# Graph layer on one core: each sorted tile gathers its own last slot on 32, 64 or 96 partitions, where pairs of tiles shared a full one

## The chip, the cores and the metric

One core of a Trainium2 chip runs the whole kernel. The metric is the device time of one launch in microseconds. The engines are PE (TensorE), DVE (VectorE), ACT (ScalarE), POOL (GpSimd) and SP (SyncE); POOL issues the gathers.

## The reference

For each of 8 graphs with 1024 nodes and 128 features, every node takes its first 25 neighbours (those of lowest number, which is what top_k over negative numbers gives), the maximum over their features, and a linear layer on its own features beside that maximum; then relu, a residual and a layer norm. B, N, C and S are 8, 1024, 128 and 25 here.

```python
def reference(x, adj, W, b):                      # adj: 8 x 1024 x 1024
    mask = adj != 0
    vals, idx = top_k(where(mask, -arange(N), -inf), 25)
    feats = where(vals > -inf, x[idx], -inf)      # gather of rows
    agg = feats.max(axis=2)
    agg = where(mask.sum(-1) <= 25, maximum(agg, 0), agg)
    out = relu(concat([x, agg]) @ W + b)
    return layernorm(x + out)
```

## The kernel before, in words

The adjacency is random, with some nodes of high degree and many of low degree. For each graph the kernel finds the degree of every node and sorts the nodes by it, highest first. The sorted nodes make 8 tiles of 128, one node to a partition. Tile 0 holds the nodes of highest degree, tile 7 those of lowest, so that the later tiles need fewer neighbour slots. `SLOTS` is 14, 7, 5, 4, 3, 3, 2, 1 for tiles 0 to 7 (tile 0 has its 25 neighbours folded over the partitions, since only its first nodes need the last slots).

- **Index.** PE packs the adjacency into bits and brings them into sorted order; DVE finds each sorted node's neighbours with 8-maximum instructions and writes their numbers as `near`, then as `index` (`make_index`, `to_index`, L905). `share` (L901) copies the last column of three tiles into the column of another tile.
- **Gathers.** POOL goes through the tiles in `GATHER_ORDER` = 0, 1, 2, 3, 5, 6, 7, 4 and issues for each slot one indirect DMA (`gather`, L337): for each partition one row of 128 floats from HBM into `rows`. Before a tile's gathers it waits that the tile's buffers are free (`s_free`) and, once for each graph, for the index (`s_index`). The graphs follow one another: POOL issues all gathers of graph n+1 behind those of graph n.
- **Reduction.** DVE takes the maximum over a tile's slots when `s_rows[t]` says that all its rows have landed (`reduce_head` for tile 0, `reduce_tiles` for the others; the reductions have line L736, the maxima with a last slot L1016, the copies for tiles of one slot L1007 and L1011). While POOL gathers for one graph, DVE sorts the next ones and finishes the one before.
- **Back to the order of the nodes.** The aggregate is split into three bf16 parts (ACT L592 and L597, DVE L1045 and L1051), and PE multiplies them with the transposed permutation (L465), then with the weights (L481, L487); DVE and ACT do the layer norm (L1059 to L1076, L620, L627).
- **The last graph** has nothing beside it. Its tiles are finished in four groups, `LAST` = [0], [1, 2, 3], [5, 6, 7], [4], so that PE multiplies the parts of one group while the next one lands.

What the change touches is the last slot of tiles 1, 2, 3, 5, 6 and 7. By their rank only the first 32, 64, 96, 32, 64 and 96 of the 128 nodes of these tiles can have that many neighbours. In the kernel before, two such tiles share one slot of 128 partitions: 32 partitions for tile 1 beside 96 for tile 3, 64 for tile 2 beside 64 for tile 6, 32 for tile 5 beside 96 for tile 7. `LAST_SLOT` says for each tile in which tile's slot its last one lies and on which partitions; `ROTATE` turns the order of the nodes within a tile, so that its first nodes sit on those partitions. With this a graph has 36 gathers of 128 rows: 14, 6, 5, 4, 2, 1, 1, 3 in `GATHER_ORDER`.

Of the kernel before, what the change touches and what calls it, by code (L numbers as in the profile page):

```python
# [7 lines left out]
ALU = mybir.AluOpType  # L8
# [8 lines left out]
P = 128  # L17
B, N, C = 8, 1024, 128
S = 25
T = N // P  # L20
# [23 lines left out]
SLOTS = [FULL + N_HALF + N_QUARTER, 7, 5, 4, 3, 3, 2, 1]  # L44


LAST_SLOT = {1: (3, 3, 96, 128), 2: (2, 4, 64, 128), 3: (3, 3, 0, 96),
             5: (7, 0, 96, 128), 6: (2, 4, 0, 64), 7: (7, 0, 0, 96)}

ROTATE = [(P - a) % P for a in (LAST_SLOT[t][2] if t in LAST_SLOT else 0 for t in range(T))]  # L50
GATHERS = [SLOTS[t] - (t in LAST_SLOT and LAST_SLOT[t][0] != t) for t in range(T)]
FIRST = [sum(GATHERS[:t]) for t in range(T + 1)]
LIMIT = [2.0 * N] * CLS
LIMIT[FULL], LIMIT[FULL + 1], LIMIT[FULL + HALF] = 3 * P // 4, P // 2, P // 4
for _t in range(1, T):
    LIMIT[SLOTS[_t]] = min(LIMIT[SLOTS[_t]], _t * P)
    if _t in LAST_SLOT:
        _a, _b = LAST_SLOT[_t][2:]
        LIMIT[SLOTS[_t] - 1] = min(LIMIT[SLOTS[_t] - 1], _t * P + _b - _a)

V0 = 32
V1 = 8
# [31 lines left out]
def column(t, k):  # L94

    return V0 + V1 * (t - 1) + k
# [26 lines left out]
def constants():  # L123

    c = np.zeros((P, NCONST), np.float32)
    p = np.arange(P)

    def put(name, a):
        c[:, CONST[name][0]:CONST[name][1]] = a

    pack = np.zeros((P, PK), np.float32)
    pack[p, p // BITS] = 2.0 ** (p % BITS)
    pack[:, GB] = 1.0
    put("pack", pack)
    put("before", p[:, None] < p[None, :])
    put("ident", p[:, None] == p[None, :])
    put("base", (G - np.arange(G)) * 2.0 ** BITS)
    put("classes", np.arange(CLS))
    put("limit", np.array(LIMIT))
    put("bit", np.arange(BITS))  # L140
    put("power", 2.0 ** np.arange(BITS))
    put("offset", np.arange(B) * TABLE)

    node = np.stack([P * t + (p + ROTATE[t]) % P for t in range(T)], axis=1)
    put("node", node)
    put("minus_node", -node)
    return c


def gnn_kernel(nc, x, x_t, table, adj_t, w, bias, const, out):  # L150
    with ExitStack() as ctx:
        def sb(name, shape, dt):
            return ctx.enter_context(nc.sbuf_tensor(name, shape, dt))
# [4 lines left out]
        def sem(name):  # L158
            return ctx.enter_context(nc.semaphore(name))
# [3 lines left out]
        count_i = sb("count_i", [P, N], I32)  # L163
# [3 lines left out]
        base = sb("base", [P, G], BF16)  # L167
# [38 lines left out]
        near = sb("near", [P, NV + NF], F32)  # L206
        index = sb("index", [P, 2, NV + NF], U32)
        rows = sb("rows", [P, FIRST[T], C], F32)
        head = sb("head", [P, 7, C], F32)
        agg = sb("agg", [P, T, C], F32)  # L210
# [51 lines left out]
        s_rows = [sem(f"rows_gathered_{t}") for t in range(T)]  # L262
# [71 lines left out]
        @block.gpsimd  # L334
        def _(pool):
            def gather(dst, idx, done):
                pool.indirect_dma_start(dst, None, table, bass.IndirectOffsetOnAxis(ap=idx, axis=0)).then_inc(done, 16)  # L337

            def spare(n):

                flag = pool.value_load(spare_flag[0:1, bass.ds(n, 1)], min_val=0, max_val=CLS)
                with pool.If(flag > 0):
                    with pool.Fori(0, T):
                        pool.wait_ge(s_spidx, 1)
                        pool.sem_clear(s_spidx)
                        for k in range(S):
                            if k % SPARE == 0 and k > 0:
                                pool.wait_ge(s_spfree, 1)
                                pool.sem_clear(s_spfree)
                            gather(sp_rows[:, k % SPARE, :], sp_index[:, k:k + 1], s_sprows)  # L350

            def gathers(n, side):
                first = isinstance(n, int) and n == 0
                pool.wait_ge(s_index, 1 if first else 3 * n + 3)
                spare(n)
                for t in GATHER_ORDER:
                    if not isinstance(n, int) or n > 0:
                        pool.wait_ge(s_free[t], 1)
                        pool.sem_clear(s_free[t])
                    if first and t == 1:  # L360
                        pool.wait_ge(s_index, 3)
                    columns = (list(range(FULL)) + list(range(FOLD, FOLD + NF)) if t == 0 else
                               [column(t, k) for k in range(GATHERS[t])])
                    for k, col in enumerate(columns):
                        if first and t == 0 and k == FULL:
                            pool.wait_ge(s_index, 2)
                        gather(rows[:, FIRST[t] + k, :], index[:, side, col:col + 1], s_rows[t])


            for t in range(T):  # L370
                for a, b, node in ((0, P - ROTATE[t], P * t + ROTATE[t]), (P - ROTATE[t], P, P * t)):
                    if a < b:
                        ins = pool.iota(count_i[:, P * t + a:P * t + b], [[1, b - a]], base=node, channel_multiplier=0)
            ins.then_inc(s_count, 1)
            gathers(0, 0)
            gathers(1, 1)
            with pool.Fori(1, B // 2) as pair:
                gathers(2 * pair, 0)
                gathers(2 * pair + 1, 1)
# [320 lines left out]
        def _(v):  # L700
# [34 lines left out]
            def reduce_slots(dst, src):  # L735
                return v.tensor_reduce(dst, src.rearrange("p k c -> p c k"), AX.X, ALU.max)  # L736
# [155 lines left out]
                    step(v.tensor_copy(near[s * h:(s + 1) * h, c0:c0 + k], near[0:h, a + i:a + QUARTER:4]))  # L892
                step(v.tensor_copy(near[THIRD, c1 - 1:c1], near[THIRD, FULL:FULL + 1]))

            def share(step):

                step.settle(step.done - 1)
                for t, (host, slot, a, b) in LAST_SLOT.items():
                    if host != t:
                        to, own = column(host, slot), column(t, SLOTS[t] - 1)  # L900
                        step(v.tensor_copy(near[a:b, to:to + 1], near[a:b, own:own + 1]))  # L901

            def to_index(n, side, a, b):

                return v.tensor_scalar(index[:, side, a:b], near[:, a:b], const_of("offset")[:, bass.ds(n, 1)], None, ALU.add)  # L905
# [6 lines left out]
            def make_index(step, n, side):  # L912

                head_nodes(step, nodes_of)
                fold(step)
                share(step)
                step.settle()
                to_index(n, side, 0, NV + NF).then_inc(s_index, 3)
                spare(n, side)
                v.sem_inc(s_extract, 1)  # L920
# [24 lines left out]
            def first_other_index(step):  # L945
                v.wait_ge(s_keys, 3)
                other_groups(step)
                expand(step, 0, GROUP[0])
                for work in nodes_of:
                    step(work())  # L950
                step.settle()
                share(step)
                step.settle()
                to_index(0, 0, V0, NV).then_inc(s_index, 1)
                spare(0, 0)
                v.sem_inc(s_extract, 1)
# [39 lines left out]

            def reduce_tiles(step, n, tiles):

                made = {}
                for t in tiles:  # L1000
                    v.wait_ge(s_rows[t], 16 * GATHERS[t] * (n + 1))
                    whole = SLOTS[t] - (t in LAST_SLOT)
                    src = rows[:, FIRST[t]:FIRST[t] + whole, :]
                    if whole > 1:
                        made[t] = step(reduce_slots(agg[:, t, :], src))
                    elif whole == 1:
                        made[t] = step(v.tensor_copy(agg[:, t, :], src[:, 0, :]))  # L1007
                    else:

                        a, b = LAST_SLOT[t][2:]  # L1010
                        step(v.tensor_copy(agg[a:b, t, :], rows[a:b, FIRST[t], :]))  # L1011
                        step(v.memset(agg[b:P, t, :], 0.0))
                for t, (host, slot, a, b) in LAST_SLOT.items():
                    if max(t, host) in tiles and SLOTS[t] > 1:
                        step.settle(made.get(t))
                        step(v.tensor_tensor(agg[a:b, t, :], agg[a:b, t, :], rows[a:b, FIRST[host] + slot, :], ALU.max))  # L1016

            def free_rows(step, tiles):

# [111 lines left out]
            step = Steps()  # L1131
# [10 lines left out]
            with v.Fori(1, B // 2 - 1) as pair:  # L1142
                step = Steps()
# [3 lines left out]
            step = Steps()  # L1147
# [3 lines left out]
            for g, tiles in enumerate(LAST):  # L1151
                a, b = tiles[0], tiles[-1] + 1
# [12 lines left out]
            for t in range(T // 2, T):  # L1165
                ins = v.tensor_scalar(y[:, t, :], z[:, t, :], inv_std[:, t:t + 1], shift[:, t:t + 1], ALU.mult, ALU.add)
# [29 lines left out]
```

## Time and profile before

| what | us |
|---|---|
| median of the runs | 436.81 (2 runs: 436.68 and 436.93) |
| span of the profiled execution, first to last instruction | 434.6 |
| between the span and the median of the runs | 2.2 |
| POOL busy in the span | 301.1 |
| DVE busy in the span | 330.8 |

The span runs from the first to the last instruction of one execution; a run's time has a little more around it. A busy share is an average over the whole span. A group of instructions has a line of the kernel, an engine, an operation, what is written from what, a count, its busy time and the mean of one. POOL's rows for a gather show what the engine itself spends on it; the data land later.

### The profile page before, as it was taken

Reading aid. Unit: us, or ns where it says so; the run is one execution under the profiler, and the core shown is the slowest. Engines: PE = TensorE matmul, PEld = TensorE weight load, DVE = VectorE, ACT = ScalarE, POOL = GpSimd, SP = SyncE. Lnnn points to the kernel's source line nnn. Section 1 sums busy time; section 2 is a strip of 40 time slices with the busy share of each in tenths; the row PEclk is TensorE's granted clock in tenths of the full one; section 3 lists DMA queues with packets and bytes.
Section 4 is the critical chain, followed back from the end, with each engine's and each line's share of the span. In section 5 each row is a group of like instructions: output and inputs, shape, how many; then the busy total and the mean of one; then the engine's idle time right before and its main releaser. Section 6 shows DMA issues by size and latency. Waiting matters only on the chain.

```text
span 434.6 us, 7474 instructions
## 1 busy us (share of the span) xinstructions
PE 274.9 (63%) x2480; PEld 186.9 (43%) x2488; DVE 330.8 (76%) x1061; ACT 225.1 (52%) x292; POOL 301.1 (69%) x304
## 2 busy tenths in 40 slices
PE   0574741899929982559809983599910954192981
PEld 0374541675816572334805563355800432042431
DVE  3598988899998987389968989499928893409745
ACT  1492689538954896049942896259614100410232
POOL 1017877777777777877777777777777777777720
PEclk9988775688975997559965998559975875588597
DMA  8989392186239623864238613142252315231321
GB/s 309 409 322 308 104 375 58 50 320 203 57 99 373 200 57 100 308 191 123 58 98 336 238 55 97 49 137 52 53 150 58 94 48 151 59 88 48 109 69 48
DMA packets 36312, 65.86 MB, mean 152 GB/s; under 512 B 5681, under 2 KB 22449, under 8 KB 36274
## 3 DMA queue, kind: packets, MB, share of 16 engines
q1 hardware_dynamic: 18994, 42.34, 27.1%
q0 software_dynamic: 9216, 18.89, 16.2%
q10 hardware_dynamic: 8064, 4.19, 3.3%
q8 instruction: 15, 0.25, 0.2%
q14 instruction: 23, 0.19, 0.1%
HBM read 61.20 MB, written 4.19 MB: 150 GB/s over the span
## 4 chain that ended last, share of the span: by engine, by line
POOL 49%; DVE 22%; issue 16%; DMA 5%; PE 4%; POOLq 1%; ACT 1%; DVEq 1%; another core or an unknown queue 1%; SPq 0%
POOL rows L337 49%; DVE perm L854 3%; DMA raw<-in_adj_t 3%; DMA rows<-in_table,index 2%; PE bank L465 2%; DVE agg L736 2%; DVE mask L820 2%; DVE tops L871 1%; DVE head L736 1%; DVE near L744 1%; DVE found L746 1%; DVE keys_left L746 1%; DVE tops L744 1%; DVE agg L1016 1%
## 5 line engine op out<-in xcount | busy, mean ns | idle before, releaser
L337 POOL DMA_INDIRECT rows<-in_table,index x288 | 299.2, 1039 | 114.7 <-issue 99.2
L465 PE MATMUL bank<-perm_t,part 128*128 128x512 bf16 x376 | 89.0, 399 | 36.8 <-DVE part L1051 35.5
L465 PEld LDWEIGHTS bank<-perm_t,part 128*128 128x128 bf16 x384 | 38.6, 102 | 85.4 <-issue 46.4
L438 PE MATMUL bank<-bits,perm 128*128 128x128 bf16 x512 | 62.6, 228 | 2.6 <-DVE perm L854 2.6
L439 PE MATMUL bank<-high,perm 128*128 128x128 bf16 x512 | 62.5, 224 | 0.0
L606 ACT ACTIVATE distance<-rank_row,cst 128x1024 f16<-128x1024 f16 x48 | 54.6, 1138 | 3.0 <-ACT y L627 3.0
L736 DVE TENSOR_REDUCE agg<-rows 128x128 f32<-128x384 f32 (+3 forms) x40 | 31.4, 810 | 32.5 <-DMA rows<-in_table,index 32.3
L438 PEld LDWEIGHTS bank<-bits,perm 128*128 128x128 bf16 x512 | 51.4, 100 | 4.8 <-issue 2.9
L439 PEld LDWEIGHTS bank<-high,perm 128*128 128x128 bf16 x512 | 51.5, 101 | 0.1
L610 ACT ACTIVATE perm_t<-distance 128x1024 bf16<-128x1024 f16 x48 | 50.7, 1057 | 1.5
L394 PE MATMUL bank<-pack,mask 128*128 128x17 bf16 x512 | 16.5, 174 | 51.4 <-DVE mask L820 51.4
L479 PE MATMUL bank<-bias_row,ones_row 1*128 1x512 f32 x32 | 29.9, 1031 | 26.0 <-DVE z L1059 12.9
L592 ACT CAST part<-agg 128x1024 bf16<-128x1024 f32 (+2 forms) x11 | 8.9, 812 | 57.3 <-DVEq L1036 57.3
L394 PEld LDWEIGHTS bank<-pack,mask 128*128 128x128 bf16 x512 | 14.9, 101 | 53.0 <-DVE mask L820 44.3
L481 PEld LDWEIGHTS bank<-w_self,xt_in 128*128 128x128 f32 x128 | 26.1, 302 | 21.8 <-issue 21.8
L620 ACT ACTIVATE std<-mean_var,eps 128x4 f32<-128x4 f32 x16 | 4.8, 301 | 52.4 <-DVE mean_var L1067 52.4
L820 DVE TENSOR_SCALAR mask<-raw 128x2048 bf16<-128x2048 int32 x21 | 24.9, 1230 | 7.5 <-issue 3.7
L481 PE MATMUL bank<-w_self,xt_in 128*128 128x128 f32 x128 | 30.5, 412 | 0.0
L854 DVE TENSOR_SCALAR perm<-count,rank 128x1024 bf16<-128x1024 f16 (+2 forms) x72 | 27.4, 453 | 0.0
L627 ACT ACTIVATE y<-z,shift,inv_std 128x128 f32<-128x128 f32 x60 | 24.7, 481 | 3.8 <-ACT y L627 3.8
L597 ACT CAST part<-rest 128x1024 bf16<-128x1024 f32 (+2 forms) x11 | 8.9, 812 | 26.6 <-DVE rest L1045 26.6
L616 ACT COPY agg_t<-bank 128x512 f32<-128x512 f32 x16 | 9.2, 577 | 24.6 <-PE bank L465 24.5
(98 smaller groups left out, 455.3 us busy)
## 6 DMA issues: line engine op xcount, KB each, us to landing
raw<-in_adj_t SPq DMA_DIRECT2D x32, 1024.0 KB, 5.5
rows<-in_table,index POOLq DMA_INDIRECT x288, 2.9
xt_in<-in_x_t SPq DMA_DIRECT2D x8, 512.0 KB
x_in<-in_x SPq DMA_DIRECT2D x8, 512.0 KB, 3.8
out<-y ACTq DMA_DIRECT2D x15, 256.0 KB, 2.7
out<-y SPq DMA_DIRECT2D x1, 256.0 KB, 2.8
cst<-in_const ACTq DMA_DIRECT2D x1, 247.5 KB, 4.9
w_self<-in_w SPq DMA_DIRECT2D x1, 64.0 KB
```

Of the source, the lines that this page charges most:

```text
L337: pool.indirect_dma_start(dst, None, table, bass.IndirectOffsetOnAxis(ap=idx, axis=0)).then_inc(done, 16)
L394: last = nc.tensor.matmul(bits_ps(t // 3)[:, t % 3, j, :], mask[:, j, t * P:(t + 1) * P], pack[:, :], start=True, stop=True)
L438: nc.tensor.matmul(dst, weights, bits[:, t, :, 0:GB], start=(t == 0), stop=False)
L439: last = nc.tensor.matmul(dst, weights, high[:, t, :], start=False, stop=(t == T - 1))
L465: last = nc.tensor.matmul(aggt_ps[h][:, :], part[:, k, r, :], turned, start=(r == 0 and k == 0), stop=(complete and r == tiles[-1] and k = ...
L479: nc.tensor.matmul(out_ps[h][:, :], ones_row[:, :], bias_row[:, :], start=True, stop=False)
L481: last = nc.tensor.matmul(dst, xt_in[:, t * P:(t + 1) * P], w_self[:, :], start=False, stop=False)
L606: nc.scalar.activation(distance[:, t % 2, :], rank_row[:, side, :], ACT.Abs, bias=cst[:, CONST["minus_node"][0] + t:CONST["minus_node"][0] ...
L610: nc.scalar.activation(perm_t[:, side, t, :], distance[:, t % 2, :], ACT.Relu, bias=1.0, scale=-1.0).then_inc(s_permt, 1)
L736: return v.tensor_reduce(dst, src.rearrange("p k c -> p c k"), AX.X, ALU.max)
L820: v.tensor_scalar(mask[:, 2 * q:2 * q + 2, :], raw[:, 2 * q:2 * q + 2, :], 0.0, None, ALU.not_equal).then_inc(s_mask[q], 1)
L854: ins = v.tensor_scalar(perm[:, t, a:b], count[:, a:b], rank[:, t:t + 1], None, ALU.is_equal)
```

## The change

Each of the six tiles has its own last slot again, gathered on its first `PARTIAL[t]` = 32, 64 or 96 partitions. No tile is turned, no column is copied into another tile, and the index ramp `count_i` is written by one instruction. A graph has 39 gathers: 14, 7, 5, 4, 3, 2, 1, 3 in `GATHER_ORDER`, six of them short. The maximum with the short slot now stands directly behind its tile's own reduction. `LIMIT`, the sizes that the data may have, comes out the same. Line numbers of the changed kernel are some 4 to 18 lower.

```diff
-LAST_SLOT = {1: (3, 3, 96, 128), 2: (2, 4, 64, 128), 3: (3, 3, 0, 96),
-             5: (7, 0, 96, 128), 6: (2, 4, 0, 64), 7: (7, 0, 0, 96)}
-
-ROTATE = [(P - a) % P for a in (LAST_SLOT[t][2] if t in LAST_SLOT else 0 for t in range(T))]
-GATHERS = [SLOTS[t] - (t in LAST_SLOT and LAST_SLOT[t][0] != t) for t in range(T)]
+PARTIAL = {1: P // 4, 2: P // 2, 3: 3 * P // 4, 5: P // 4, 6: P // 2, 7: 3 * P // 4}
+GATHERS = list(SLOTS)
...
-                        gather(rows[:, FIRST[t] + k, :], index[:, side, col:col + 1], s_rows[t])
+                        n_rows = PARTIAL[t] if t in PARTIAL and k == SLOTS[t] - 1 else P
+                        gather(rows[0:n_rows, FIRST[t] + k, :], index[0:n_rows, side, col:col + 1], s_rows[t])
...
-            def share(step):
-
-                step.settle(step.done - 1)
-                for t, (host, slot, a, b) in LAST_SLOT.items():
-                    if host != t:
-                        to, own = column(host, slot), column(t, SLOTS[t] - 1)
-                        step(v.tensor_copy(near[a:b, to:to + 1], near[a:b, own:own + 1]))
...
-                    whole = SLOTS[t] - (t in LAST_SLOT)
+                    whole = SLOTS[t] - (t in PARTIAL)
...
-                for t, (host, slot, a, b) in LAST_SLOT.items():
-                    if max(t, host) in tiles and SLOTS[t] > 1:
-                        step.settle(made.get(t))
-                        step(v.tensor_tensor(agg[a:b, t, :], agg[a:b, t, :], rows[a:b, FIRST[host] + slot, :], ALU.max))
+                    if t in PARTIAL:
+                        b, last = PARTIAL[t], rows[:, FIRST[t] + SLOTS[t] - 1, :]
+                        if whole:
+                            step.settle(made)
+                            step(v.tensor_tensor(agg[0:b, t, :], agg[0:b, t, :], last[0:b, :], ALU.max))
+                        else:
+                            step(v.tensor_copy(agg[0:b, t, :], last[0:b, :]))
+                            step(v.memset(agg[b:P, t, :], 0.0))
```

POOL, the gathers of tiles 3, 5, 6 and 7 of one graph in the kernel before (a DMA row has the partitions and elements that are written; rows_free_3 is tile 3's `s_free`):

```order
L359 ISA [waits rows_free_3]
L337 DMA rows<-in_table,index 128x128 x4
L359 ISA [waits rows_free_5]
L337 DMA rows<-in_table,index 128x128 x2
L359 ISA [waits rows_free_6]
L337 DMA rows<-in_table,index 128x128
L359 ISA [waits rows_free_7]
L337 DMA rows<-in_table,index 128x128
```

The same place on POOL in the changed kernel:

```order
L355 ISA [waits rows_free_3]
L333 DMA rows<-in_table,index 128x128 x3
L333 DMA rows<-in_table,index 96x128
L355 ISA [waits rows_free_5]
L333 DMA rows<-in_table,index 128x128 x2
L333 DMA rows<-in_table,index 32x128
L355 ISA [waits rows_free_6]
L333 DMA rows<-in_table,index 128x128
L333 DMA rows<-in_table,index 64x128
L355 ISA [waits rows_free_7]
L333 DMA rows<-in_table,index 96x128
```

Tiles 3 and 7 have as many gathers as before, with a last one of 96 rows; tiles 5 and 6 have one more each, of 32 and of 64. Tile 1, ahead of these rows, has one more of 32, and tile 2's last is of 64.

DVE, the group [5, 6, 7] of the last graph in the kernel before (rows_gathered_5 is tile 5's `s_rows`):

```order
L736 TENSOR_REDUCE agg<-rows 128x128 [waits rows_gathered_5]
L1007 COPY agg<-rows 128x128 [waits rows_gathered_6]
L1011 COPY agg<-rows 96x128 [waits rows_gathered_7]
L1012 MEMSET agg 32x128
L1016 TENSOR_TENSOR agg<-agg,rows 32x128 [waits vector_steps]
L1016 TENSOR_TENSOR agg<-agg,rows 64x128 [waits vector_steps]
```

The same group in the changed kernel:

```order
L730 TENSOR_REDUCE agg<-rows 128x128 [waits rows_gathered_5]
L995 TENSOR_TENSOR agg<-agg,rows 32x128 [waits vector_steps]
L990 COPY agg<-rows 128x128 [waits rows_gathered_6]
L995 TENSOR_TENSOR agg<-agg,rows 64x128 [waits vector_steps]
L997 COPY agg<-rows 96x128 [waits rows_gathered_7]
L998 MEMSET agg 32x128
```

The two maxima of tiles 5 and 6 have moved from behind the wait for tile 7's rows to ahead of it; the wait is now for the last short gather of the group.

## Rows read from the trace of the kernel before

**Rows 1.** The page, busy time, share of the span and instructions of each engine
```profile
span 434.6 us, 7474 instructions
PE 274.9 (63%) x2480; PEld 186.9 (43%) x2488; DVE 330.8 (76%) x1061; ACT 225.1 (52%) x292; POOL 301.1 (69%) x304
```

**Rows 2.** The page, the chain that ended last, share of the span by engine
```profile
POOL 49%; DVE 22%; issue 16%; DMA 5%; PE 4%; POOLq 1%; ACT 1%; DVEq 1%; another core or an unknown queue 1%; SPq 0%
```

**Rows 3.** Line L337 (gathers) by graph: stretch, length, busy (count), clock, DMA share, GB/s
```profile
29.90:78.92 49.02, 38.35 (x36) 0.70 0.60 199
...
370.00:416.58 46.58, 35.90 (x36) 0.70 0.30 79
sum 384.58, POOL 299.19; mean POOL 37.40
```

**Rows 4.** Tile rows on POOL: duration ns min/median/max, first and last start us
```profile
L337 POOL DMA_INDIRECT rows<-in_table,index x288: 940/944/3157, 29.9 to 415.6; - x144
```

**Rows 5.** The page, costliest groups: busy us, mean ns | idle before
```profile
L337 POOL DMA_INDIRECT rows<-in_table,index x288 | 299.2, 1039 | 114.7 <-issue 99.2
```

**Rows 6.** Groups by form on POOL: the index ramp, busy us, mean ns
```profile
L373 POOL IOTA count_i<- 128x128 int32 x5 | 1.0, 224 | 0.4 <-POOLq L1189 0.4
...
L373 POOL IOTA count_i<- 128x32 int32 x2 | 0.3, 144 | 0.0
```

**Rows 7.** Groups by form on DVE: the maximum on 32 and on 96 partitions
```profile
L1016 DVE TENSOR_TENSOR agg<-agg,rows 32x128 f32<-32x128 f32 x16 | 4.6, 289 | 0.5
...
L1016 DVE TENSOR_TENSOR agg<-agg,rows 96x128 f32<-96x128 f32 x8 | 2.4, 295 | 0.2
```

**Rows 8.** Timeline of POOL from 190 us: start us, us, instruction [idle before]
```profile
190.22 0.94 POOL L337 DMA_INDIRECT rows<-in_table,index  x1 [0.30 <-issue]
191.47 1.72 POOL L337 DMA_INDIRECT rows<-in_table,index  x1 [0.30 <-issue]
193.49 1.92 POOL L337 DMA_INDIRECT rows<-in_table,index  x1 [0.31 <-issue]
195.71 0.95 POOL L337 DMA_INDIRECT rows<-in_table,index  x1 [0.30 <-issue]
```

**Rows 9.** Timeline of DVE in the same stretch
```profile
191.22 1.15 DVE L1045 SCALAR_TENSOR_TENSOR rest<-agg,low,part 128x896 f32<-128x896 f32 x1
...
193.38 1.22 DVE L836 SCALAR_TENSOR_TENSOR high<-bits,base 128x1024 bf16<-128x1024 bf16 x1
```

**Rows 10.** Timeline of DVE, the last steps of an index
```profile
206.20 0.39 DVE L901 COPY near<-near 32x1 f32<-32x1 f32 x3
206.75 0.27 DVE L905 TENSOR_SCALAR index<-near,cst 128x94 uint32<-128x94 f32 x1 [0.15 <-DVE near L901]
```

**Rows 11.** Timeline of POOL, first gather of the graph of that index
```profile
226.32 1.83 POOL L337 DMA_INDIRECT rows<-in_table,index  x1 [0.30 <-issue]
```

**Rows 12.** The chain that ended last from 406 us: start us, us, what
```profile
406.89 3.66 DMA rows<-in_table,index
...
414.35 4.04 PE bank L465 x18
418.39 0.12 issue
418.51 5.34 PE bank L465 x24
```

**Rows 13.** Timeline of DVE, tiles 5 to 7 of the last graph
```profile
414.87 0.22 DVE L1011 COPY agg<-rows 96x128 f32<-96x128 f32 x1 [0.20 <-DMA rows<-in_table,index]
...
415.37 0.60 DVE L1016 TENSOR_TENSOR agg<-agg,rows 32x128 f32<-32x128 f32 x2
...
417.81 0.56 DVE L1051 TENSOR_TENSOR part<-rest,part 128x384 bf16<-128x384 f32 x1 [0.58 <-ACT part L597]
```

**Rows 14.** Timeline of POOL, last gathers of tile 3 and of tile 7
```profile
406.89 0.94 POOL L337 DMA_INDIRECT rows<-in_table,index  x1 [0.30 <-issue]
...
411.88 0.94 POOL L337 DMA_INDIRECT rows<-in_table,index  x1 [0.30 <-issue]
```

**Rows 15.** Timeline of PE from 414 us [idle before, what ended it]
```profile
414.35 9.51 PE L465 MATMUL bank<-perm_t,part 128*128 128x512 bf16 x42 [1.14 <-DVE part L1051]
```

More of the change, by code:

```diff
@@ L56 @@
     LIMIT[SLOTS[_t]] = min(LIMIT[SLOTS[_t]], _t * P)
-    if _t in LAST_SLOT:
-        _a, _b = LAST_SLOT[_t][2:]
-        LIMIT[SLOTS[_t] - 1] = min(LIMIT[SLOTS[_t] - 1], _t * P + _b - _a)
+    if _t in PARTIAL:
+        LIMIT[SLOTS[_t] - 1] = min(LIMIT[SLOTS[_t] - 1], _t * P + PARTIAL[_t])
 V0 = 32
@@ L142, in constants @@
     put("offset", np.arange(B) * TABLE)
-    node = np.stack([P * t + (p + ROTATE[t]) % P for t in range(T)], axis=1)
+    node = np.stack([P * t + p for t in range(T)], axis=1)
     put("node", node)
@@ L366, in gathers @@
                             pool.wait_ge(s_index, 2)
-                        gather(rows[:, FIRST[t] + k, :], index[:, side, col:col + 1], s_rows[t])
[L370 to L373, printed above, removed]
+                        n_rows = PARTIAL[t] if t in PARTIAL and k == SLOTS[t] - 1 else P
+                        gather(rows[0:n_rows, FIRST[t] + k, :], index[0:n_rows, side, col:col + 1], s_rows[t])
+            ins = pool.iota(count_i[:, :], [[1, N]], base=0, channel_multiplier=0)
             ins.then_inc(s_count, 1)
@@ L915, in make_index @@
                 fold(step)
-                share(step)
                 step.settle()
@@ L950, in first_other_index @@
                     step(work())
-                step.settle()
-                share(step)
                 step.settle()
@@ L997, in reduce_tiles @@
             def reduce_tiles(step, n, tiles):
-                made = {}
                 for t in tiles:
                     v.wait_ge(s_rows[t], 16 * GATHERS[t] * (n + 1))
-                    whole = SLOTS[t] - (t in LAST_SLOT)
+                    whole = SLOTS[t] - (t in PARTIAL)
                     src = rows[:, FIRST[t]:FIRST[t] + whole, :]
+                    made = None
                     if whole > 1:
-                        made[t] = step(reduce_slots(agg[:, t, :], src))
+                        made = step(reduce_slots(agg[:, t, :], src))
                     elif whole == 1:
[L1007 to L1012, printed above, removed]
-                for t, (host, slot, a, b) in LAST_SLOT.items():
-                    if max(t, host) in tiles and SLOTS[t] > 1:
-                        step.settle(made.get(t))
-                        step(v.tensor_tensor(agg[a:b, t, :], agg[a:b, t, :], rows[a:b, FIRST[host] + slot, :], ALU.max))
+                        made = step(v.tensor_copy(agg[:, t, :], src[:, 0, :]))
+                    if t in PARTIAL:
[6 more added lines that the diff above has]
+                            step(v.memset(agg[b:P, t, :], 0.0))
             def free_rows(step, tiles):
```

## The prediction

> **What bounds the kernel now.** I read the page's busy times first, then its chain of work, then one line by stage, then single gathers. In the busy times VectorE (DVE) looks fullest, with 330.8 us of a 434.6 us span, and GpSimd (POOL) comes second with 301.1 us [rows 1]. The chain says otherwise: 49% of the span lies on POOL and another 16% is "issue", time in which an engine waited for nothing that the profile shows [rows 2]. Cutting POOL's gathers by graph settles it. The first graph's 36 gathers fill 29.90 to 78.92 us and the eighth's 370.00 to 416.58 us; the other six lie between, and from one graph to the next there is only the usual short gap [rows 3]. So POOL works without a real pause for 387 of the 434.6 us: 30 us before it, 18 us behind it. VectorE's busy share is an average; it is the engine that waits for rows.
>
> One gather of 128 rows takes 944 ns in the median [rows 4]. In the eighth graph 46.58 us minus 35.90 us busy leaves 10.68 us for 35 gaps, 0.305 us each [rows 3]; single rows show the same 0.30 [rows 8]. An undisturbed gather thus costs POOL 0.944 + 0.305 = 1.25 us. The mean is 1039 ns [rows 5]: some gathers take longer, 288 x (1.039 - 0.944) = 27 us in all. Examples are 1.72 and 1.92 us, which lie over VectorE instructions of some 1.2 us each [rows 8, 9].
>
> **What the change does to POOL.** Per graph three gathers come on top, so 24 in the run, 312 for 288. The number of rows does not change: three gathers of 128 rows become 32 + 64 + 96 + 32 + 64 + 96 = 384. Hence a part of a gather's time that goes with its rows adds nothing, and a part that each gather pays whatever its rows is paid 24 times more. Call what is fixed inside the busy time f. The sum is 24 x (0.305 + f), if the gap between gathers stays as it is; it has stayed 0.30 behind gathers of 0.94 and of 1.72 us alike [rows 8].
>
> No row shows a gather of fewer than 128 rows, so f is bounded from both sides. With f = 0, the whole busy time going with the rows: 24 x 0.305 = 7.3 us. With f = 0.944, nothing going with them: 24 x 1.249 = 30.0 us. I see no reason in the trace for a short gather to cost more than a whole one. Two rows help to choose. On the same engine the index ramp costs 224 ns for 128 columns and 144 ns for 32 [rows 6]: (224 - 144) / 96 = 0.83 ns a column, leaving 117 ns, 52%, that does not shrink. A gather of the same build would have f = 0.52 x 0.944 = 0.49. VectorE's maximum takes 289 ns on 32 partitions and 295 ns on 96 [rows 7]: partitions that work side by side are nearly free, which points to f near 0.944. The nearest row is the gather itself, at its full price; I take the middle of 0.49 and 0.944, f = 0.72, so 24 x (0.305 + 0.72) = **24.6 us**.
>
> Whether the 27 us of long gathers grow is a term of its own. If each added gather got its share, it would be 24 x 0.095 = 2.3 us more. In the eighth graph, which has no mask and no next graph to sort beside it, the excess is 35.90 - 36 x 0.944 = 1.9 us, against 38.35 - 34.0 = 4.4 us in the first [rows 3]. So it goes with VectorE's work, which the change does not enlarge, and I take 0, with 2.3 us as the upper end. The Trainium skill (SBUF — State Buffer, "Who interferes with whom") says that the two engines share a port pair and that the one that comes later blocks fully; by that rule too the loss belongs to VectorE's instructions, and the sum has 0 here. The trace agrees as far as the long gathers stand beside such instructions.
>
> **What it does elsewhere.** VectorE loses the three small copies per graph that put one tile's nodes into another's column, 0.39 us [rows 10]. It keeps five maxima per graph; each now stands behind its own tile's reduction instead of at the end. All that is hidden: the next graph's index is ready at 206.75 + 0.27 = 207.0 us and its first gather starts at 226.32 [rows 10, 11], 19 us of cover, and slower gathers make the cover larger. Each maximum now waits for its reduction with the next tiles' reductions queued behind it, and behind those the step that frees the row buffers for POOL; these waits, as long as one reduction's end at most, are paid from the same cover. If it were gone, the copies would be worth 8 x 0.39 = 3.1 us. The index ramp is one instruction for eleven; the first gather starts at 29.90 us [rows 3], long after either, so it is worth nothing.
>
> **The end of the run** is where the order matters. In the eighth graph the chain goes from tile 3's gathers over their landing to 18 matmuls at 414.35 us, then, after 0.12 us, to 24 more [rows 12]. These 24 need tiles 5, 6 and 7, whose last values are ready at 417.81 + 0.56 = 418.37 us [rows 13], while the 18 end at 418.39: two paths in balance. Tile 7's gather ends 4.99 us after tile 3's last (412.82 against 407.83) [rows 14]. In the changed kernel two short gathers stand between, and tile 7's own is of 96 rows: with f = 0.72 (1.75 ns a row) the distance is 3 x 1.25 + 1.08 + 1.14 + 1.19 = 7.16 us, so the path through tile 7 falls 2.2 us behind the other and sets the end alone. All 24 added gathers lie ahead of tile 7's landing, so the whole 24.6 us reach it. Behind it there is a small gain: two maxima, 0.60 us [rows 13], used to stand after tile 7's copy and now stand ahead of it. Net, **-0.6 us**. Tile 4's three gathers are unchanged and come 3.75 us after tile 7's, ahead of PE's need for them.
>
> **Sum.** 434.6 + 24.6 - 0.6 = 458.6 us of span. The runs lie at 436.68 and 436.93 us, median 436.81, so 2.2 us lie around the span: **460.8 us**, 5.5% slower. About 2% (8.7 us) can be told from no change.
>
> **Rivals.**
> A: a short gather costs as much as a whole one, f = 0.944. For it: VectorE's rows, where partitions are nearly free [rows 7]. Against it: POOL's own ramp shrinks with its size [rows 6]. 30.0 - 0.6 = 29.4 us, 466.2 us. The Trainium skill (DMA: Bandwidth & Descriptors, "Anatomy of one DMA — SWDGE (gpsimd) path") says that one can emit a lot of descriptors before their incremental cost shows; that is this rival. No run here has shown it yet.
> B: the busy time goes almost wholly with the rows, f up to 0.08. Then 24 x 0.385 - 0.6 = 8.6 us or less, down to 6.7: 443.5 to 445.4 us, within 2%. Against it is the 52% of the ramp that does not shrink [rows 6].
> C, the other side: the gap too belongs to the work on the rows, so that a gather's whole 1.25 us goes with them, 9.8 ns a row. As many rows then take as long, and what is left is -0.6 us: 436.2 us, no slower, and no further than that unless the removed copies matter. It decides if a gather of 32 rows with its gap takes 0.31 us. Against it: the gap does not follow a gather's length [rows 8].
> D: the wait of 2 us that the matmuls at the end now meet lets TensorE's clock fall. Those 24 matmuls run at 5.34 us [rows 12]; at half the rate they would take 5.3 us more, on top of the forecast: 466.1 us. Against it: a wait of 1.14 us already stands ahead of 414.35 us [rows 15], and the 18 matmuls behind it take 4.04 / 18 = 0.22 us each, as the 24 do.
>
> **How the numbers follow.** Forecast, with f between 0.09 and 0.9: 0.64. A: 0.24. B: 0.06. C: 0.03. D: 0.03. Low end: 447 us, f near 0.14. High end: A with part of the 2.3 us for long gathers, 468 us. B and C hold 0.09: 0.08 within 2%, and 0.01 that the removed copies count and make it faster by over 2%. Slower by over 2%: the rest, 0.91.
>
> **What would show it.** POOL's gathers: 312, busy 299.2 + 24 x 0.72 = 316.5 us, mean 1.01 us; durations of 32, 64 and 96 rows of 0.78, 0.83 and 0.89 us, each still followed by 0.30; no pause between graphs; a graph of undisturbed gathers longer by 3.1 us. At the end TensorE waits some 2 us between the 18 and the 24 matmuls, for tiles 5 to 7. The forecast is wrong if a gather of 32 rows takes under 0.3 us or about 0.94, if the gap changes with the rows, or if POOL begins to wait for VectorE.

## The result and the profile after

The changed kernel takes 465.26 us (median of 2 runs, 464.46 and 466.07) against 436.81 us: a ratio of 1.0653, with a 95% interval of 1.0626 to 1.068. It is slower, as forecast, and by 28.5 us where 24.0 were forecast.

The page of the changed kernel, busy times and the chain by engine:

```profile
span 462.7 us, 7471 instructions
...
PE 278.2 (60%) x2488; PEld 186.6 (40%) x2488; DVE 327.3 (71%) x1037; ACT 224.9 (49%) x292; POOL 321.2 (69%) x318
...
POOL 59%; issue 19%; DVE 10%; DMA 5%; PE 1%; POOLq 1%; ACT 1%; another core or an unknown queue 1%; DVEq 0%; SPq 0%; ACTq 0%
```

POOL's busy time rose by 20.1 us and DVE's fell by 3.5 us; 59% of the chain is POOL, where it was 49% [rows 1, 2]. The gathers by graph, their line now being L333:

```profile
core 0: us, POOL busy (x), PEclk, DMA share, GB/s
30.66:83.63 52.97, 41.39 (x39) 0.66 0.56 184
...
395.35:445.45 50.10, 38.52 (x39) 0.68 0.29 74
sum 412.67, POOL 320.00; mean POOL 40.00
```

This answers to [rows 3] and splits the added span. The first gather starts 0.76 us later (30.66 for 29.90). From there to the end of the last gather it is 445.45 - 30.66 = 414.79 us for 386.67, **28.1 us more**. From there to the end of the span it is 17.25 us for 18.0, 0.8 us less. The sum is 28.1, the difference of the spans. Of the middle part, 320.0 - 299.2 = 20.8 us are busy time of gathers and 24 x 0.305 = 7.3 us are gaps. The first 0.76 us don't belong to the change: of the runs below, e4_ladder, whose beginning is that of the kernel before, started its gathers at 30.60 us, and e5_order, with that of the changed kernel, at 29.81. That they cancel the 0.8 us at the end is chance.

What a short gather costs stands in the timeline of POOL, here the end of the sixth graph, from tile 3's last slot to tile 7's:

```profile
333.25 0.93 POOL L333 DMA_INDIRECT rows<-in_table,index  x1 [0.30 <-issue]
334.49 0.95 POOL L333 DMA_INDIRECT rows<-in_table,index  x1 [0.30 <-issue]
335.74 0.94 POOL L333 DMA_INDIRECT rows<-in_table,index  x1 [0.30 <-issue]
336.99 0.87 POOL L333 DMA_INDIRECT rows<-in_table,index  x1 [0.30 <-issue]
338.16 0.95 POOL L333 DMA_INDIRECT rows<-in_table,index  x1 [0.30 <-issue]
339.41 0.91 POOL L333 DMA_INDIRECT rows<-in_table,index  x1 [0.30 <-issue]
340.63 0.92 POOL L333 DMA_INDIRECT rows<-in_table,index  x1 [0.30 <-issue]
```

By their order these are gathers of 96 rows (0.93 us), two whole ones, 32 rows (0.87), a whole one, 64 rows (0.91) and 96 rows (0.92). A gather of 32 rows, a quarter of a whole one's, saves 7% of its busy time and nothing of the gap.

At the end of the run TensorE now waits between the two blocks of matmuls that were in balance before [rows 12, 13]. PE and DVE in the last graph of the changed kernel:

```profile
438.02 6.95 PE L459 MATMUL bank<-perm_t,part 128*128 128x512 bf16 x24
446.38 5.34 PE L459 MATMUL bank<-perm_t,part 128*128 128x512 bf16 x24 [1.42 <-DVE part L1033]
```

```profile
443.32 0.22 DVE L997 COPY agg<-rows 96x128 f32<-96x128 f32 x1 [0.69 <-DMA rows<-in_table,index]
443.62 0.17 DVE L998 MEMSET agg<- 32x128 f32 x1
...
445.68 0.56 DVE L1033 TENSOR_TENSOR part<-rest,part 128x384 bf16<-128x384 f32 x1 [0.58 <-ACT part L591]
```

The 24 matmuls of the first line are the 18 of before with the six of the group ahead of them. The wait is 1.42 us, for the parts of tiles 5 to 7, and the 24 matmuls behind it take the same 5.34 us as before. From the start of tile 7's copy to the end of those parts it is 2.92 us, where it was 418.37 - 414.87 = 3.50 [rows 13], since the two maxima no longer stand in between.

### The profile page after: what moved, and what is told of

It is laid out like the page before. It is cut to its first block, busy times and chain, and to the rows that moved or that the text cites. A ratio compares the mean times of both kernels' runs of the same rounds, so it can differ in the third digit from the quotient of the medians.

```text
span 462.7 us, 7471 instructions
## 1 busy us (share of the span) xinstructions
PE 278.2 (60%) x2488; PEld 186.6 (40%) x2488; DVE 327.3 (71%) x1037; ACT 224.9 (49%) x292; POOL 321.2 (69%) x318
## 4 chain that ended last, share of the span: by engine, by line
POOL 59%; issue 19%; DVE 10%; DMA 5%; PE 1%; POOLq 1%; ACT 1%; another core or an unknown queue 1%; DVEq 0%; SPq 0%; ACTq 0%
POOL rows L333 59%; DMA rows<-in_table,index 3%; DMA raw<-in_adj_t 3%; DVE perm L848 2%; DVE agg L730 1%; DVE mask L814 1%; ACT y L621 1%; POOLq L337 1%; PE bank L403 1%; DVE head L730 1%; DVE tops L865 0%; DVE stats L1046 0%; SPq L303 0%; DVEq L1004 0%
## 5 line engine op out<-in xcount | busy, mean ns | idle before, releaser
L333 POOL DMA_INDIRECT rows<-in_table,index x312 | 320.0, 1026 | 123.6 <-issue 107.7
L459 PE MATMUL bank<-perm_t,part 128*128 128x512 bf16 x384 | 94.6, 410 | 41.4 <-DVE part L1033 41.3
L432 PE MATMUL bank<-bits,perm 128*128 128x128 bf16 x512 | 60.6, 224 | 2.8 <-DVE perm L848 2.8
L433 PE MATMUL bank<-high,perm 128*128 128x128 bf16 x512 | 60.5, 220 | 0.0
L432 PEld LDWEIGHTS bank<-bits,perm 128*128 128x128 bf16 x512 | 50.4, 99 | 4.6 <-issue 2.7
L433 PEld LDWEIGHTS bank<-high,perm 128*128 128x128 bf16 x512 | 50.5, 99 | 0.1
L473 PEld LDWEIGHTS bank<-bias_row,ones_row 1*128 1x128 f32 x32 | 7.1, 275 | 48.4 <-ACT bits L550 29.9
L591 ACT CAST part<-rest 128x1024 bf16<-128x1024 f32 (+2 forms) x11 | 8.9, 812 | 26.6 <-DVE rest L1027 26.6
```

Of the source, the lines that this page charges most:

```text
L432: nc.tensor.matmul(dst, weights, bits[:, t, :, 0:GB], start=(t == 0), stop=False)
L433: last = nc.tensor.matmul(dst, weights, high[:, t, :], start=False, stop=(t == T - 1))
L459: last = nc.tensor.matmul(aggt_ps[h][:, :], part[:, k, r, :], turned, start=(r == 0 and k == 0), stop=(complete and r == tiles[-1] and k = ...
L473: nc.tensor.matmul(out_ps[h][:, :], ones_row[:, :], bias_row[:, :], start=True, stop=False)
```

## The experiments

Three theories stood against one another. **F**: each gather pays 0.305 us of gap and about 0.85 us of busy time whatever its rows, and 0.74 ns a row. **A**: its price does not depend on the rows at all. **R**: time goes with the rows, and what the change costs comes from its other parts (the order of the maxima, the unturned tiles). F's numbers were read from the changed kernel's rows; the experiments put them to tests of another kind.

**More rows in as many gathers** (e1_full39), an edit of the changed kernel:

```diff
-                        n_rows = PARTIAL[t] if t in PARTIAL and k == SLOTS[t] - 1 else P
+                        n_rows = P
```

> The changed kernel with its six short gathers at the full 128 rows: 39 gathers a graph, 384 rows a graph more. The rows beyond a tile's first 32, 64 or 96 nodes land in slots that nobody reads there. Theory F (each gather pays 0.305 us of gap and about 0.85 us whatever its rows, and 0.74 ns a row on top): 3072 rows x 0.74 ns = 2.3 us over the changed kernel, about 467.5 us, 1.070 of the kernel before. Theory A (a gather costs the same whatever its rows): no difference, 465 us. Theory R (the time goes with the rows, and what the change costs comes from elsewhere): 3072 x 7.4 ns = 23 us more, 488 us.

Measured: 466.98 us, ratio 1.0713 (1.0688 to 1.0738). That is 0.6% of 437 us, 2.6 us, over the changed kernel's ratio, though the two intervals all but touch; POOL's gathers are busy for 322.5 us against 320.0, 2.5 us more. The gathers on the page of this run:

```profile
L333 POOL DMA_INDIRECT rows<-in_table,index x312 | 322.5, 1034 | 123.7 <-issue 107.5
```

R with its 23 us is out. F fits; A is not far enough off for times to tell, and the ladder below tells it.

**A third of the change** (e2_own57), an edit of the kernel before:

```diff
-              5: (7, 0, 96, 128), 6: (2, 4, 0, 64), 7: (7, 0, 0, 96)}
+              5: (5, 2, 0, 32), 6: (2, 4, 0, 64), 7: (7, 0, 0, 96)}
...
+                        i, j = {(5, 2): (0, 32), (7, 0): (0, 96)}.get((t, k), (0, P))
+                        gather(rows[i:j, FIRST[t] + k, :], index[i:j, side, col:col + 1], s_rows[t])
```

> The kernel before with one of its three shared slots given up: tiles 5 and 7 have their own, of 32 and of 96 rows; the pairs 1 and 3, 2 and 6 still share. 37 gathers a graph, a third of the change. Theory F: 8 x (0.305 + 0.85) = 9.2 us over the kernel before, 446.1 us, ratio 1.021. Theory R, with the loss in one place such as the maxima's order or the first pair: anything but a third, 436.8 us if the place is in the other two pairs, 465 us if it is in this one.

Measured: 445.73 us, ratio 1.0211 (1.019 to 1.0233), a third of the change's 6.5% for a third of its gathers.

**As many rows in more gathers, elsewhere** (e3_split1), an edit of the kernel before that leaves alone all that the change touches:

```diff
+                        halves = ((0, 64), (64, P)) if t == 1 and k < 3 else ((0, P),)
+                        for i, j in halves:
+                            gather(rows[i:j, FIRST[t] + k, :], index[0:j - i, side, col:col + 1], s_rows[t])
...
+                    v.wait_ge(s_rows[t], 16 * (GATHERS[t] + 3 * (t == 1)) * (n + 1))
```

> The kernel before, sharing and VectorE's work as they are, with the first three gathers of tile 1 each split into two of 64 rows: 39 gathers a graph for as many rows as before, away from anything that the change touches. The second half of each takes its indices from the first 64 partitions, so that half of tile 1 gets other rows than the reference's in three slots. Theory F: each split gather costs 2 x (0.305 + 0.85 + 64 x 0.00074) instead of 1.25 us, 1.16 us more; 24 of them 27.7 us, 464.5 us, ratio 1.063. Theory R (the loss of the change comes from its order, its own slots or its turning of nodes): 436.8 us, no change.

Measured: 464.78 us, ratio 1.0659 (1.0634 to 1.0684). It is the change's own ratio without any other part of the change. The timeline of POOL shows three of the six halves, behind a whole gather:

```profile
361.52 0.94 POOL L337 DMA_INDIRECT rows<-in_table,index  x1 [0.30 <-issue]
362.77 0.90 POOL L337 DMA_INDIRECT rows<-in_table,index  x1 [0.31 <-issue]
363.98 0.90 POOL L337 DMA_INDIRECT rows<-in_table,index  x1 [0.30 <-issue]
365.19 0.90 POOL L337 DMA_INDIRECT rows<-in_table,index  x1 [0.30 <-remote]
```

Half the rows, 0.90 us for 0.94. R is refuted for good: the number of gathers does it.

**A ladder of rows** (e4_ladder), gathers behind those of the last graph of the kernel before:

```diff
+            for n, r in enumerate(list(range(16, P + 1, 16)) + list(range(P, 0, -16))):
+                gather(ladder[0:r, n % 8, :], index[0:r, 1, 0:1], s_ladder)
...
+            pool.wait_ge(s_ladder, 16 * 16)
```

> The kernel before with 16 gathers added behind the last graph's, where they delay nothing that the output needs: 16, 32, 48 to 128 rows and then down again, into a buffer that nobody reads. The time is a little longer at the end and says nothing. Theory F: durations on POOL in a straight line, about 0.86 us at 16 rows and 0.944 at 128, gap 0.30 at each. Theory A: 0.94 at each. Theory R: 0.12 us at 16 rows. If the price goes in steps (of 32 or of 64 rows) the ladder shows these.

Its timeline of POOL, the way down from 128 rows in steps of 16:

```profile
428.76 0.95 POOL L339 DMA_INDIRECT ladder<-in_table,index  x1 [1.78 <-DMA ladder<-in_table,index]
430.01 0.94 POOL L339 DMA_INDIRECT ladder<-in_table,index  x1 [0.31 <-issue]
431.25 0.93 POOL L339 DMA_INDIRECT ladder<-in_table,index  x1 [0.30 <-issue]
432.49 0.91 POOL L339 DMA_INDIRECT ladder<-in_table,index  x1 [0.30 <-issue]
433.70 0.91 POOL L339 DMA_INDIRECT ladder<-in_table,index  x1 [0.30 <-issue]
434.92 0.88 POOL L339 DMA_INDIRECT ladder<-in_table,index  x1 [0.30 <-issue]
436.10 0.87 POOL L339 DMA_INDIRECT ladder<-in_table,index  x1 [0.30 <-issue]
437.28 0.86 POOL L339 DMA_INDIRECT ladder<-in_table,index  x1 [0.30 <-issue]
```

A line without steps: (0.95 - 0.86) / 112 = 0.8 ns a row (0.74 from the 0.944 us that whole gathers take), and about 0.85 us at no rows. The way up agrees within 0.01 us, but for the gather of 64 rows, which took 0.96. A is out too, though only just: nine tenths of the busy time are fixed.

**The order of the maxima** (e5_order), an edit of the changed kernel:

```diff
-                    if t in PARTIAL:
-                        b, last = PARTIAL[t], rows[:, FIRST[t] + SLOTS[t] - 1, :]
...
+                for t in tiles:
+                    if t in PARTIAL and SLOTS[t] > 1:
+                        b, last = PARTIAL[t], rows[:, FIRST[t] + SLOTS[t] - 1, :]
+                        step.settle(made[t])
+                        step(v.tensor_tensor(agg[0:b, t, :], agg[0:b, t, :], last[0:b, :], ALU.max))
```

> The changed kernel with VectorE's order of before: the maxima with the short last slots stand behind all reductions of a group again, so that at the end of the run two of them stand behind tile 7's copy. The gathers are as in the changed kernel. Theory F: the end, from POOL's last gather to the last instruction, 17.25 us in the changed kernel, grows by the 0.6 us of two maxima to 17.8 us, and nothing else moves: about 0.6 us more in the time. Theory R (the order of the maxima costs the change its time in each graph): 8 times as much or more, some 5 to 28 us, and here less time than in the changed kernel.

Measured: 464.94 us, ratio 1.0649 (1.0625 to 1.0673), no difference to the change's 1.0653, and 0.6 us are less than these intervals can show. The trace has it at its place, on DVE in the last graph:

```profile
443.26 0.22 DVE L993 COPY agg<-rows 96x128 f32<-96x128 f32 x1 [1.23 <-DMA rows<-in_table,index]
443.56 0.17 DVE L994 MEMSET agg<- 32x128 f32 x1
443.76 0.48 DVE L999 TENSOR_TENSOR agg<-agg,rows 32x128 f32<-32x128 f32 x2
...
446.07 0.56 DVE L1034 TENSOR_TENSOR part<-rest,part 128x384 bf16<-128x384 f32 x1 [0.58 <-ACT part L591]
```

From tile 7's copy to the parts it is 446.63 - 443.26 = 3.37 us, against 2.92 in the changed kernel: the order is worth 0.45 us on this path, once, at the end. From POOL's last gather to the end it is 462.9 - 445.4 = 17.5 us, where 17.8 were expected and the changed kernel has 17.25. Of a loss in the other graphs, which R needs, the times show nothing.

**Fewer gathers** (e6_drop3), the kernel before without three gathers of tile 1:

```diff
+                        if t == 1 and k < 3:
+                            continue
...
-                    src = rows[:, FIRST[t]:FIRST[t] + whole, :]
+                    src = rows[:, FIRST[t] + 3 * (t == 1):FIRST[t] + whole, :]
```

> The kernel before with three whole gathers of tile 1 left out in each graph, and out of tile 1's reduction: 33 gathers a graph. The output lacks three of tile 1's neighbours. Theory F, with POOL still the bound: 24 x 1.249 = 30 us less, 406.5 us, ratio 0.931. If VectorE or the adjacency loads took over as the bound at once, the gain would be cut short: VectorE's 330.8 us busy and its other waits of some 55 us put that at about 390 us at the least, so a ratio between 0.931 and 1 would show it.

Measured: 409.85 us, ratio 0.9389 (0.937 to 0.9407): 26.6 us less where F had 30. POOL did its part: its gathers go from 30.60 to 387.87 us, 357.27 us for 386.67, 29.4 less, without a pause. The rest is at the end, where 408.3 - 387.87 = 20.4 us follow the last gather for 18.0. DVE there, ahead of tile 3's reduction:

```profile
383.87 0.29 DVE L1053 TENSOR_TENSOR part<-rest,part 128x128 bf16<-128x128 f32 x1 [0.36 <-ACT part L599]
384.08 0.58 DVE L738 TENSOR_REDUCE agg<-rows 128x128 f32<-128x384 f32 x1
```

Tile 3's reduction no longer waits for its rows but stands directly behind other work of DVE's, 5 us after its last gather. The chain that ended last agrees; POOL has 49% of it in the kernel before [rows 2]:

```profile
DVE 58%; POOL 16%; issue 13%; DMA 4%; PE 4%; DVEq 2%; ACT 1%; SPq 0%; POOLq 0%; another core or an unknown queue 0%; ACTq 0%
```

With 33 gathers a graph DVE has become the bound at the end of the run. What still fewer gathers would gain was not run.

**Fewer bytes a row** (e7_width), eight whole gathers behind the last graph's:

```diff
+            for n, c in enumerate([16, 32, 64, 128, 128, 64, 32, 16]):
+                pool.indirect_dma_start(ladder[:, n, 0:c], None, table.rearrange("r (k c) -> (r k) c", c=c),
+                                        bass.IndirectOffsetOnAxis(ap=index[:, 1, 0:1], axis=0)).then_inc(s_ladder, 16)
```

> The kernel before with 8 gathers of 128 rows added behind the last graph's, of 16, 32, 64 and 128 floats a row and then down again, into a buffer that nobody reads; the time is longer at the end and says nothing. Theory F with a price by instruction and row: 0.944 us each, whatever the bytes. If bytes count in POOL's price: 0.86 us at 16 floats and 0.944 at 128, or less.

Measured on POOL: 0.94 us for each but the first, of 16 floats, which took 1.14 and whose twin at the end took 0.94. The first, the fourth (128 floats) and the last:

```profile
416.11 1.14 POOL L383 DMA_INDIRECT ladder<-in_table,index  x1 [0.30 <-issue]
...
420.05 0.94 POOL L383 DMA_INDIRECT ladder<-in_table,index  x1 [0.30 <-issue]
...
425.04 0.94 POOL L383 DMA_INDIRECT ladder<-in_table,index  x1 [0.30 <-issue]
```

An eighth of the bytes costs POOL what all of them cost.

**The long gathers.** What is left beside the price of a gather are the 27 us by which some run long. A mask (L820 on DVE) turns a quarter of a graph's adjacency into zeros and ones. In three runs ScalarE takes over masks from DVE, in edits of the kernel before. The first (e8_mask2):

```diff
-        return [[], [0, 1, 2, 3], [2, 3], [3]][n]
-    return [3]
+        return [[], [0, 1, 2, 3], [2, 3], [2, 3]][n]
+    return [2, 3]
```

> The kernel before with two instead of one of a graph's four mask quarters made by ScalarE from the fourth graph on, so five VectorE masks of 1.2 us fewer in the run. The gathers are untouched. Theory S (the 27 us by which gathers run long come from VectorE instructions beside them, and POOL's time is the bound): three masks in a row stretch two gathers by 1.36 and 0.59 us in the kernel before, 0.65 us a mask; 5 x 0.65 = 3.2 us less, 433.2 us, ratio 0.993. Rival (the gathers run long for another reason, such as the adjacency loads): no change, or slower by ScalarE's 3.8 us a graph if that comes to matter.

Then three quarters, `[1, 2, 3]` in both places (e9_mask3):

> The same with three of the four quarters on ScalarE: ten VectorE masks of 1.2 us fewer in the run. Theory S: 10 x 0.65 = 6.5 us less, 430 us, ratio 0.985. Rival: no change, or slower, as ScalarE gets 7.7 us more work in each of these graphs.

And all four (e10_mask4):

> All four mask quarters on ScalarE from the fourth graph on, 15 VectorE masks of 1.2 us fewer than in the kernel before. Theory S by what the two runs before it gave (about 0.4 us a mask): some 6.5 us less than the kernel before, 430 us, ratio 0.985. Rival: ScalarE, with 15.3 us for the masks of each such graph, gets late with what POOL or TensorE waits for, and the gain of ten masks (0.989) shrinks; POOL would then show gaps over 0.31 us, or the end of the run would grow.

Measured: 434.64 us, ratio 0.995 (0.9935 to 0.9966), with two quarters; **432.05 us**, 0.9887 (0.9868 to 0.9905), with three; 438.51 us, 1.0039 (1.0024 to 1.0054), with four. The gathers of the three kernels, busy us and mean ns | idle before, for 299.2, 1039 of the kernel before [rows 5]; e8_mask2 has 297.6, 1033. First with three quarters, then with four:

```profile
L337 POOL DMA_INDIRECT rows<-in_table,index x288 | 294.2, 1022 | 115.1 <-issue 100.2 <-remote 14.6 <-DVEq L1022 0.3
```

```profile
L337 POOL DMA_INDIRECT rows<-in_table,index x288 | 289.4, 1005 | 126.4 <-issue 101.5 <-DVEq L993 12.1 <-remote 11.6
```

Theory S holds for the masks: ten fewer beside the gathers take 5.0 us off their time, fifteen 9.8 us, where S had 6.5 for ten. The 1.6 us of five masks can't be told from chance: e4_ladder and e7_width, whose graphs gather as in the kernel before, have 299.2 and 297.9 us. With three quarters the 5.0 us are the run's gain, 1.1% or 4.9 us. With four the rival comes true. POOL waits three times, 12.1 us, for the buffers of tile 0 (L993), which it did in no kernel before. What DVE waited for, with four quarters:

```profile
DVE rest L1045 <- ACT part L592: 35.4, 9, 8.9
```

DVE waits for the cast that ScalarE makes behind its masks; that wait was 16.0 us with three quarters. In `step` of ScalarE `make_mask` stands ahead of `high_part`, so the masks delay the cast, the cast delays DVE, and DVE delays the freeing of the buffers. One graph shows the three steps, ScalarE's last mask and cast, DVE's wait and POOL's:

```profile
196.10 1.91 ACT L586 ACTIVATE mask<-mask 128x2048 bf16<-128x2048 bf16 x1
...
197.92 1.03 ACT L592 CAST part<-agg 128x1024 bf16<-128x1024 f32 x1
...
199.16 0.35 DVE L1045 SCALAR_TENSOR_TENSOR rest<-agg,floor,part 128x128 f32<-128x128 f32 x1 [8.61 <-ACT part L592]
...
224.34 0.95 POOL L337 DMA_INDIRECT rows<-in_table,index  x1 [4.04 <-DVEq L993]
```

The kernel with three quarters is faster than both kernels of this case, than the kernel before by 1.1%.

## Why the prediction was right, and where it was short

- **The bound.** POOL works without a pause before and after the change, and three gathers more or fewer a graph move its span by 28.1 up and 29.4 us down. That reading held.
- **Rows stay, gathers count.** The sum 24 x (0.305 + f) has the right form; the gap stayed 0.30 us behind short gathers too. e3_split1 gives the same 6.6% with nothing else changed.
- **The size of f was too small**, and this is the step that missed. The prediction took 0.72, the middle between the index ramp's share of 52% (0.49) and the whole gather (0.944). Measured it is 0.85: 24 x (0.305 + 0.85) = 27.7 of the 28.1 us, and not 24.6. The index ramp, whose size is in columns and not in partitions, was a poor neighbour; VectorE's maxima on 32 and 96 partitions [rows 7] pointed the right way. The Trainium skill (DMA: Bandwidth & Descriptors, "Anatomy of one DMA — SWDGE (gpsimd) path") says that many descriptors can be emitted before their cost shows. The ladder agrees, with 0.8 ns a row beside 1.15 us a gather.
- **Rival A**, 466.2 us, came nearer to the measured 465.26 us than the forecast of 460.8. Its mechanism is not quite the one: a short gather is cheaper, by up to 0.07 us.
- **The long gathers.** They were to cost nothing more, and the excess over 0.944 us a gather is 320.0 - 312 x 0.944 = 25.5 us after the change, 27.3 before. The 48 short gathers make up that drop: they have 3072 rows fewer than whole ones, at 0.74 ns 2.3 us. That DVE's masks make gathers long is shown by e9 and e10, but for a part of the excess only: with fifteen masks gone 289.4 - 288 x 0.944 = 17.5 us are left, and what makes these was not tried. The Trainium skill (SBUF — State Buffer, "Who interferes with whom") has the two engines share ports. The runs agree with that and don't prove it.
- **The end.** The path through tile 7 set the wait between the two blocks, 1.42 us on TensorE for the 2 us forecast. The forecast's own terms give 2.2 - 0.6 = 1.6 us, since the maxima that are gone from this path shorten the wait too. Tile 7's gather ended 441.70 - 434.32 = 7.38 us after tile 3's last, for 7.16. Landings moved as well: tile 3's reduction started 437.46 - 434.32 = 3.14 us after its last gather, for 2.74 before, and tile 7's copy 443.32 - 441.70 = 1.62 us after its own, for 2.05. The gain from the maxima was 0.45 to 0.6 us, for 0.6. Tile 7 did not set the end quite alone: the chain that ended last comes from tile 4's rows over ScalarE to its copy of PE's result (L610), and PE stands idle for 0.27 us between its last matmuls with the permutation and the next (L481), for 0.02 in the kernel before.
- **Rivals B, C and D** did not come: a gather of 32 rows takes 0.87 us, the gap does not follow the rows, and the last 24 matmuls keep their 5.34 us, at a granted clock of 1.00 (2.4 GHz) in both kernels.

## What to carry to other kernels

In this kernel an indirect DMA from POOL is priced by the instruction. Once POOL issues such gathers back to back, pack rows into full 128 partitions before anything else: here 1.15 us for each gather that goes, and hardly anything for rows or bytes. Where the trace has no row for the new size, the nearest row is the same instruction at its full price, and another operation of the same engine says little (52% fixed for the index ramp, 90% for the gather). Where POOL is the bound, look next at what DVE runs beside it, and move that only until the engine that takes it over delays the buffers that POOL waits for.

## What the runs showed that was not expected

Hardly anything of a gather's price depends on what it moves: with 16 rows of 512 bytes POOL is busy for 0.86 us, with 128 rows for 0.944. Rows of 64 and of 512 bytes cost it the same 0.94 us. The page's counts for the queue of the gathers (packets, MB, share of the DMA engines) go the same way, in the kernel before, the changed one and e1_full39:

```profile
q0 software_dynamic: 9216, 18.89, 16.2%
q0 software_dynamic: 9984, 18.89, 16.4%
q0 software_dynamic: 9984, 20.47, 17.2%
```

That is 32 packets for each of 288 and of 312 gathers, whatever their rows. Whether the fixed 0.85 us is the price of these 32 packets no run shows.
